# Key rows saved three times and loaded by three transfers, batch 1's projections inside the attention loop, padding blocks written before the last batch is routed

## Chip, cores and metric

The kernel runs on 1 core of one Trainium2 chip. The metric is device time in microseconds (us) of one execution; lower is better. The engines are named as the profile names them: PE (TensorE matmul), PEld (its weight loads), DVE (VectorE), ACT (ScalarE), POOL (GpSimd), SP (SyncE). A q behind a name (SPq, ACTq) is the sequencer that issues transfers.

## The reference, cut to what matters

One transformer layer on x of shape 4 x 512 x 128, 16 heads of 8 dimensions, then a mixture of 8 experts with 2 chosen for each token.

```python
x = x + attention(layernorm(x))      # q = x wq; k, v through a latent; rope on q and k;
                                     # block mask: page of 32 keys <= page of the query; softmax; wo
x = x + moe(layernorm(x))

scores = softmax(x @ gate_w.T)
_, sel = top_k(scores + expert_bias, 2)
order = argsort(sel_flat, stable=True)           # rows sorted by expert
routed = x[order // 2] * top_scores_sorted
h = silu(routed @ w1[e]) * (routed @ w3[e])      # HIDDEN = 352, e is the expert of the row
out[order // 2] += h @ w2[e]
```

## The kernel before

The work has three stages. All five engines run instruction lists that were written out by hand; the two lists STEPS and LAST_STEPS, made by `steps()` and `last_steps()` from the table in `stages()`, give the order of named pieces of work, and every engine walks through the same lists and emits its own part of each piece. A wait is always on a semaphore, and each engine runs strictly in order.

**Preparation.** For a batch of 512 tokens `norm_stats` (DVE) and `deviation` (POOL) give mean and deviation, `norm` or `normalise` writes the normalised tokens, PE transposes them (`turn_x`), ACT copies the transpose to xT, and PE multiplies it by the weights. Queries and keys are rotated (DVE, `rotate`, `rotate_late`) and then split into three bf16 parts whose sum is the fp32 value: three POOL operations (L423, L430, L435) and two ACT casts (`round_part0`, `round_part1`). A part has 128 rows, (dimension, head), of 512 tokens. Matmuls over heads need another layout, so that SP saves each part to HBM (`save_part`, q_dram and k_dram) and loads it back into the tile stack as rows of one dimension each (`load_stack`). A product of three parts by three parts needs nine rows for each dimension: queries (3 transfers of 24 rows, each row from the next part) and keys (the same part on three rows; 9 transfers of 8 rows, L304). Batch 0 and 1 are both prepared ahead of the loop, with their query parts on DVE (`split_queries`) and the key parts on POOL and ACT (`split`); batches 2 and 3 are prepared inside the loop by the pieces x, project, round0, round1.

**Attention loop.** A unit u is four heads of one batch; there are 16 units, four for each batch, and 4 steps per unit. In step g PE computes the scores whose maxima are needed (L1024, eleven matmul groups for each unit; DVE reduces each at L699) for unit g // 4, and, two units later, the scores again with the maxima as further rows (L1047), whose exponentials ACT takes (L540); PE then multiplies them by the values (L1063). So the first two units of maxima (steps 0 to 7) run without any exponentials beside them. The maxima of a unit are split into parts (DVE, L708 to L714), transposed on PE, copied (L721), and SP loads them into the stack (`load_shift`, L328). Projections, the output projection, the second norm and the routing of a batch (attn, out, norm2, turn, logits, choose, scale, ranks) are put into steps by the table in `stages()`.

**Experts.** Each token's two rows, scaled, are scattered by POOL to rows_dram (`send_rows`, L460), sorted by expert, and 39 blocks of 128 rows are worked through. EARLY = 16 blocks hold rows of the first three batches only; they run while batch 3 is routed (LAST_STEPS). A table of the blocks' first rows and experts is computed on DVE (`early_table`, `late_table`). For each block SP loads 128 rows (`load_block`, L372), PE transposes them, multiplies by w1 and w3 (`up`, L1151), transposes the hidden values and multiplies by w2 (`down`, L1168); ACT copies, DVE takes products (L910) and results (L915), and POOL scatters the result to y_dram (`send_result`, L486) from a ring of four buffers y_rows. `keep_where` (DVE, L904) waits for the result sent four blocks earlier. After the last rows of each expert a padding block of 128 rows is written, four by SP (`pad_even`, L358) and four by ACT (`pad_odd`, L588), and load_block(16) waits for all of them. At the end SP loads the results of each batch (L387, 8 transfers) and DVE adds them (L952, L954).

What is queued behind what matters in three places. SP starts with the saves and loads of batch 0 and 1 in one list (L309 to L322), where x of batch 2 comes behind all loads of batch 0 and the mask rows. DVE's piece ("stats", 2) stands in step 2 and waits for that x. POOL sends eight rows transfers of batch 3 in one piece, and the results of the blocks stand behind them.

## Time and profile before

| | us |
|---|---|
| median of 3 runs | 399.81 |
| lowest and highest | 396.84, 400.31 |
| the profiled execution | 397.14 |
| its span in the profile | 395.0 |

The span is what the rows below are timed in (0 to 395.0); 2.1 us of the profiled execution lie around it. The mean granted clock of PE over the span was 0.869 of full speed. In a row of the timeline the first number is the start, the second the time to the end of the last of the merged instructions, x8 their count, and the brackets give the idle time of that engine ahead of it and who ended it.

### The profile page before, as it was taken

What the parts mean: (1) busy time and instruction counts of PE and PEld (TensorE: products, weight loads), DVE (VectorE), ACT (ScalarE), POOL (GpSimd) and SP (SyncE); (2) the same over time, 40 slices, a digit from 0 to 9 for tenths busy, and PEclk for the clock granted to TensorE, in tenths of its full rate; (3) what the DMA queues carried; (4) which work ended last, traced back from release to release, by engine and by line L of the source; (5) the groups of instructions that cost most, each with busy time, mean ns of one, the idle gap of its engine ahead of it and who ended that gap; (6) DMA issues with size and microseconds to landing.
All of it is one profiled execution on the core that took longest, in us unless ns stands there. A gap on an engine that the chain in (4) does not pass through costs nothing.

```text
span 395.0 us, 6388 instructions
## 1 busy us (share of the span) xinstructions
PE 300.1 (76%) x1884; PEld 166.5 (42%) x1884; DVE 234.4 (59%) x705; ACT 163.6 (41%) x329; POOL 116.0 (29%) x124
## 2 busy tenths in 40 slices
PE   3764256978889896798858888869968699999920
PEld 1331022324435442344423343226845578778710
DVE  4549186678777888778786874613457133433405
ACT  1101000545447564465563655735652245444400
POOL 1413041135023410254002440430416444434420
PEclk9968556779999999899978996687997899999975
DMA  7024835321023113177000700011213322122028
GB/s 222 32 83 146 233 135 157 91 59 43 32 92 121 44 43 91 37 199 257 10 2 15 189 1 3 28 42 26 53 37 76 86 55 56 47 62 63 20 72 247
DMA packets 28888, 32.65 MB, mean 83 GB/s; under 512 B 4986, under 2 KB 26621, under 8 KB 28127
## 3 DMA queue, kind: packets, MB, share of 16 engines
q1 hardware_dynamic: 20936, 22.69, 20.1%
q10 hardware_dynamic: 5648, 5.34, 4.9%
q0 software_dynamic: 2272, 4.22, 3.3%
q8 instruction: 16, 0.26, 0.3%
q14 instruction: 16, 0.13, 0.1%
HBM read 23.64 MB, written 9.46 MB: 84 GB/s over the span
## 4 chain that ended last, share of the span: by engine, by line
PE 51%; DVE 20%; SPq 9%; DMA 9%; issue 6%; POOL 3%; ACT 1%; ACTq 1%; POOLq 0%; DVEq 0%
PE ps_b L1151 11%; DVE negmax L699 8%; PE ps_o L1063 7%; PE ps_a L1024 7%; PE ps_b L1047 6%; PE ps_a L1168 6%; SPq L304 4%; PE ps_a L1162 3%; DMA k_dram<-parts 2%; POOL rows_dram L460 2%; DMA stack<-shiftT 2%; PE ps_m L1071 2%; PE ps_m L992 2%; PE ps_b L988 2%; SPq L298 2%
## 5 line engine op out<-in xcount | busy, mean ns | idle before, releaser
L699 DVE TENSOR_REDUCE negmax<-ps_a 128x1 f32<-128x512 f32 (+3 forms) x176 | 108.3, 640 | 27.7 <-PE ps_a L1024 25.8
L540 ACT ACTIVATE work<-ps_b 128x1024 f32<-128x1024 f32 (+3 forms) x128 | 83.8, 703 | 85.7 <-PE ps_b L1047 85.0
L1024 PE MATMUL ps_a<-stack 96*128 96x512 bf16 (+3 forms) x256 | 69.9, 331 | 27.6 <-DVE negmax L699 24.3
L1047 PE MATMUL ps_b<-stack 99*128 99x512 bf16 (+3 forms) x256 | 61.5, 328 | 2.7 <-ACT work L540 1.9
L1151 PE MATMUL ps_b<-stack 128*128 x156 | 56.7, 488 | 1.1 <-ACT stack L594 0.7
L1024 PEld LDWEIGHTS ps_a<-stack 96*128 96x128 bf16 x256 | 22.3, 101 | 81.8 <-DVE negmax L699 63.7
L486 POOL DMA_INDIRECT y_dram<-stack x39 | 38.2, 980 | 54.6 <-DVE stack L915 45.0
L460 POOL DMA_INDIRECT rows_dram<-rows,place x32 | 31.2, 974 | 76.9 <-DVE place L810 68.1
L1063 PE MATMUL ps_o<-work,v_aug 128*32 128x128 f32 (+3 forms) x512 | 52.3, 484 | 0.0
L910 DVE TENSOR_TENSOR stack<-ps_b,stack 128x352 f32<-128x352 f32 x39 | 20.5, 525 | 26.9 <-ACT stack L600 26.6
L1168 PE MATMUL ps_a<-stack 128*128 (+1 forms) x234 | 33.9, 283 | 0.0
L1151 PEld LDWEIGHTS ps_b<-stack 128*128 128x128 f32 x156 | 28.6, 205 | 11.6 <-issue 4.0
L600 ACT ACTIVATE stack<-ps_b 128x352 f32<-128x352 f32 x39 | 18.1, 463 | 35.9 <-PE ps_b L1151 35.9
L1047 PEld LDWEIGHTS ps_b<-stack 99*128 99x128 bf16 x256 | 24.2, 105 | 19.6 <-issue 7.8
L1168 PEld LDWEIGHTS ps_a<-stack 128*128 128x128 f32 (+1 forms) x234 | 30.5, 199 | 0.2 <-issue 0.2
L904 DVE COPY stack<-stack 128x1 uint32<-128x1 uint32 x39 | 6.0, 153 | 34.5 <-DMA y_dram<-stack 32.7
L1162 PE MATMUL ps_a<-eye,stack 128*128 128x128 f32 (+1 forms) x117 | 20.0, 281 | 4.7 <-DVE stack L915 4.7
L1162 PEld LDWEIGHTS ps_a<-eye,stack 128*128 128x128 f32 (+1 forms) x117 | 14.8, 140 | 15.9 <-DVE stack L910 6.4
L606 ACT COPY stack<-ps_a 128x384 f32<-128x384 f32 x39 | 18.5, 474 | 5.0 <-PE ps_a L1162 5.0
L1063 PEld LDWEIGHTS ps_o<-work,v_aug 128*32 128x32 f32 x512 | 10.4, 112 | 18.8 <-issue 14.9
L594 ACT COPY stack<-ps_o 128x128 f32<-128x128 f32 x39 | 10.4, 266 | 18.3 <-PE ps_o L1129 13.4
L423 POOL TENSOR_TENSOR split_area<-split_area 128x512 f32<-128x512 f32 x6 | 7.6, 1268 | 33.6 <-DVE split_area L692 21.4
(147 smaller groups left out, 315.3 us busy)
## 6 DMA issues: line engine op xcount, KB each, us to landing
stack<-k_dram SPq DMA_DIRECT2D x27, 128.0 KB
stack<-q_dram SPq DMA_DIRECT2D x9, 384.0 KB
stack<-L_ffn_w ACTq DMA_DIRECT2D x2, 1408.0 KB, 15.8
stack<-rows_dram SPq DMA_DIRECT2D x39, 64.5 KB
stack<-y_dram SPq DMA_DIRECT2D x8, 256.0 KB, 4.8
k_dram<-parts SPq DMA_DIRECT2D x12, 128.0 KB, 1.8
q_dram<-parts SPq DMA_DIRECT2D x12, 128.0 KB, 1.8
stack<-c_qrows SPq DMA_DIRECT2D x3, 384.0 KB
```

The source lines that it names most:

```text
L460: nc.gpsimd.indirect_dma_start(out=rows_dram, out_offset=bass.IndirectOffsetOnAxis(ap=place[:, k, j:j + 1], axis=0), in_=rows[:, k, j, :], ...
L486: nc.gpsimd.indirect_dma_start(out=y_dram, out_offset=bass.IndirectOffsetOnAxis(ap=where[:, k, :], axis=0), in_=y_rows[:, k, :], in_offset ...
L540: nc.scalar.activation(prob[:, v % 2, 2 * j:2 * j + 2, 0:n], ps_b2[:, j, :, 0:n], ACT.Exp, scale=SCALE).then_inc(exp_done, 1)
L606: nc.scalar.copy(hidT[:, n % 2, :], ps_a[:, n % 2, 0:HP]).then_inc(hidT_copied, 1)
L699: nc.vector.tensor_reduce(to[:, a:a + nh, qt], ps_a[:, m % 2, 0:nh * P * (qt + 1)].rearrange("p (a k) -> p a k", a=nh), AXX, ALU.max, nega ...
L910: nc.vector.tensor_tensor(hid[:, n % 2, :], ps_b[:, 2 * (n % 2) + 1, 0:HID], gate[:, n % 2, :], ALU.mult).then_inc(hid_done, 1)
L1024: last = nc.tensor.matmul(ps_a[:, m % 2, a * keys:(a + 1) * keys], qs(b, h, qt * P, P, SHIFT_ROW), ks(b, h, 0, keys, SHIFT_ROW), start=Tru ...
L1047: last = nc.tensor.matmul(ps_b2[:, j, a, 0:T - kt * P], ks(b, h, kt * P, P, ROWS), qs(b, h, kt * P, T - kt * P, ROWS), start=True, stop=True)
L1063: last = nc.tensor.matmul(ps_o[a * AUG:(a + 1) * AUG, kt * P:T], v_aug[:, b % 2, c:c + AUG], prob[:, v % 2, a, 0:T - kt * P], start=kt == ...
L1151: last = nc.tensor.matmul(ps_b[:, 2 * (n % 2) + w, 0:HID], blkT[:, n % 2, :], w13[w][:, ds(of[n], 1), :], start=True, stop=True)
L1162: last = nc.tensor.transpose(ps_a[0:nj, n % 2, j * P:(j + 1) * P], hid[:, n % 2, j0:j0 + nj], eye[:])
L1168: last = nc.tensor.matmul(ps_a[:, n % 2, HP:HP + E], hidT[0:nj, n % 2, j * P:(j + 1) * P], w2_sb[0:nj, ds(of[n], 1), j, :], start=(j == 0) ...
```

## The change

- **Keys.** Each key part is saved three times by one transfer (k_dram gets one more dimension of three copies; the source is read with a repeated dimension), and the stack is loaded by 3 transfers of 24 rows, as for the queries. For batch 0 the three saves and the six loads of the keys are issued by ACT; the queries stay on SP.
- **Batch 1** is no longer prepared ahead of the loop. POOL normalises it, PE transposes it into ps_m, and its four projections stand in step 0 and 1, with the splits of queries and keys on POOL and ACT, as for batches 2 and 3. Pieces of batches 2 and 3 move to later steps; x of batch 2 is loaded ahead of the mask rows of batch 1, and ("stats", 2) moves from step 2 to 5.
- **Routing of batch 2** comes up to two steps earlier (ranks from 67 to 65), its second norm is on DVE; choose is cut in choose and pick, scale in two halves.
- **Padding.** As soon as batch 2 is counted SP writes 640 zero rows (PADS = T + P) behind each expert's rows, 8 transfers, before the first block is loaded; batch 3's rows are sent over them afterwards. The pads of SP and ACT in the last stage go.
- **Last stage.** Batch 3's ranks come after 6 blocks instead of 9; its rows are sent in four pieces with blocks between them; one function makes both tables. The results' ring y_rows has 8 buffers in place of 4.
- **End.** y_dram is laid out so that a partition's four tokens of a batch lie together; one transfer loads a batch, SP two of them and ACT two.

```diff
+PADS = T + P
+YRING = 8
...
-        k_dram = nc.dram_tensor("k_dram", (NB, PARTS, P, T), BF16, kind="Internal").ap()
+        k_dram = nc.dram_tensor("k_dram", (NB, PARTS, PARTS, P, T), BF16, kind="Internal").ap()
...
+        def save_part(queue, b, w, part):
+            if w == 0:
+                queue.dma_start(q_dram[b, part], parts[:, b % 2, 0, part, :]).then_inc(parts_saved[b][0], 16)
+            else:
+                own = parts[:, b % 2, 1, part, :].unsqueeze(1).to_broadcast([P, PARTS, T])
+                queue.dma_start(k_dram[b, part].rearrange("k p t -> p k t"), own).then_inc(parts_saved[b][1], 16)
+        def load_stack(queue, b, w, cols, loaded):
+            for j in range(PARTS):
+                src = (q_dram[b], k_dram[b, j])[w].rearrange("k (d h) t -> (k d) (h t)", d=D)
+                to = (q_stack, k_stack)[w][j:SHIFT_ROW:STEP, b % RING, cols]
+                queue.dma_start(to, src[:, cols]).then_inc(loaded, 16)
...
-            for b in range(2):
-                for part in range(PARTS):
-                    sp.wait_ge((part0_done, part1_done, part2_done)[part], b + 1)
-                    save_part(b, 1, part)
...
+            for part in range(PARTS):
+                sp.wait_ge(q_step, (2, 4, 5)[part])
+                save_part(sp, 0, 0, part)
+            sp.wait_ge(parts_saved[0][0], 16 * PARTS)
+            load_stack(sp, 0, 0, first, group0_loaded)
+            load_stack(sp, 0, 0, others, stack_loaded[0])
+            sp.dma_start(x_sb[:, tiles(2), :], x_tiles[:, tiles(2), :]).then_inc(x_loaded[2], 16)
+            mask_rows(1)
...
+            def pad(e):
+                sp.wait_ge(rows_counted, 1)
+                row = sp.value_load(free_row[0:1, e:e + 1], min_val=e * REGION, max_val=(e + 1) * REGION - PADS)
+                sp.dma_start(rows_dram[ds(row, PADS), :], c_pad).then_inc(pad_saved, 16)
...
             def load_block(n):
...
+                if n in FIRST_OF_TABLE:
+                    i = FIRST_OF_TABLE.index(n)
+                    sp.wait_ge(table_ready, 2 * i + 1)
+                    sp.wait_ge(rows_sent, 16 * 2 * QT * (NB - 1 + i))
...
+            for e in range(NE):
+                pad(e)
             for n in range(4):
                 load_block(n)
...
+            for b in (0, 2):
+                load_results(sp, b)
...
-            split(1)
-            normalise(2)
-            split(2)
-            split(3)
...
+            for b in range(1, NB):
+                if b > 1:
+                    deviation(b)
+                normalise(b)
+                split(2 * b - 1)
+                split(2 * b)
             for b in range(NB - 1):
                 second_deviation(b)
-                second_norm(b)
-                send_rows(b)
+                if b < NORMS_BY_POOL:
+                    second_norm(b)
+                for j in range(QT):
+                    send_rows(QT * b + j)
...
             round_part0(0)
+            save_keys(0)
             copy_v(0)
             round_part1(0)
-            copy_xT(1, ps_o[:])
-            round_part0(1)
-            copy_v(1)
-            round_part1(1)
+            save_keys(1)
+            save_keys(2)
+            act.wait_ge(parts_saved[0][1], 16 * PARTS)
+            load_stack(act, 0, 1, first, group0_loaded)
...
-                if n >= 4:
-                    dve.wait_ge(y_sent[k], n // 4 * 16)
+                if n >= YRING:
+                    dve.wait_ge(y_sent[n % YRING], n // YRING * 16)
...
-SAVE_AFTER = {2: 2, 3: 3, 4: 6, 5: 7}
-LOAD_AFTER = {2: 4, 3: 5, 4: 8, 5: 9}
+SAVE_AFTER = {1: 0, 2: 0, 3: 3, 4: 4, 5: 7, 6: 8}
+LOAD_AFTER = {1: 1, 2: 1, 3: 5, 4: 6, 5: 9, 6: 10}
...
-    at += [(2, "stats", 2), (12, "stats", 3)]
+    at += [(5, "stats", 2), (16, "stats", 3)]
...
-    order, m = [], 0
+    order, m = [("x", 1), ("others", 0), ("project", 4), ("project", 5)], 0
...
```

The diff leaves out the rest of the table in `stages()` and the renamed helpers; the order of the instructions that comes of it is shown at three places. The first is ACT at the start of the program, before: a copy of xT of batch 1 from ps_o follows directly on the casts of batch 0's keys.

```order
L514 COPY xT<-ps_o 128x512
L521 CAST parts<-split_area 128x512
L532 COPY v_aug<-ps_m 128x64x8
L525 CAST parts<-split_area 128x512
L514 COPY xT<-ps_o 128x512
```

ACT at the same place in the changed kernel (L286 is the threefold save, L292 the load of keys, for the first four heads and then for the other twelve):

```order
L521 CAST parts<-split_area 128x512
L286 DMA k_dram<-parts 128x3x512
L532 COPY v_aug<-ps_m 128x64x8
L525 CAST parts<-split_area 128x512
L286 DMA k_dram<-parts 128x3x512 x2
L292 DMA stack<-k_dram 24x2048 x3
L514 COPY xT<-ps_m 128x512
L292 DMA stack<-k_dram 24x6144 x3
```

The copy of xT of batch 1 now stands behind the saves, their landing, and three loads. The second place is PE at the start. Before, the transposes (L975), projections (L988) and values (L997) of batch 1 stand ahead of the first maxima (L1024):

```order
L988 MATMUL ps_b<-xT,w_proj 128x512 x4
L997 MATMUL ps_m<-w_proj,xT 128x128 x4
L975 MATMUL ps_o<-eye,xn 128x128 x4
L988 MATMUL ps_b<-xT,w_proj 128x512 x4
L997 MATMUL ps_m<-w_proj,xT 128x128 x4
L1024 MATMUL ps_a<-stack 128x512 x4
```

PE in the changed kernel (L972 batch 0's projections, L976 batch 1's, L1008 maxima):

```order
L972 MATMUL ps_b<-xT,w_proj 128x512 x4
L981 MATMUL ps_m<-w_proj,xT 128x128 x4
L962 MATMUL ps_m<-eye,xn 128x128 x4
L976 MATMUL ps_m<-xT,w_proj 128x512 x2
L1008 MATMUL ps_a<-stack 128x512 x4
L1008 MATMUL ps_a<-stack 128x384
L976 MATMUL ps_m<-xT,w_proj 128x512 x2
```

Two of batch 1's four projections still stand ahead of the first maxima, two come after the fifth; all four use one bank, ps_m, in turn with DVE. The third place is SP after the last load of maxima (shiftT), before:

```order
L328 DMA stack<-shiftT 3x16x128 x6
L371 TENSOR_LOAD first_rows
L372 DMA stack<-rows_dram 128x129
```

and in the changed kernel (one pad of eight, and the first block's load behind all of them):

```order
L331 DMA stack<-shiftT 3x16x128 x5
L359 TENSOR_LOAD free_row
L360 DMA rows_dram<-c_pad 16x5160
L370 TENSOR_LOAD first_rows
L371 DMA stack<-rows_dram 128x129
```

Eight pads of 640 rows now stand on SP's queue ahead of the first block's load.

## Rows read from the trace of the kernel before

**Rows 1.** Busy time by stretch: PE, PEld, DVE, ACT, POOL (instructions), PEclk, DMA share, GB/s.
```profile
33.00:67.40 34.40, 15.59 (x43) 5.29 (x43) 21.77 (x48) 0.58 (x1) 6.64 (x7) 0.59 0.60 180
```

**Rows 2.** Timeline of the start: start, length, engine, line, operation [idle before <-releaser].
```profile
18.29 1.15 POOL L435 TENSOR_TENSOR parts<-split_area,parts 128x512 bf16<-128x512 f32 x1 [0.90 <-ACT parts L525]
...
20.27 0.12 POOL L469 MEMSET v_aug<- 128x32 f32 x1
...
21.06 0.43 SPq L292 DMA_DIRECT2D k_dram<-parts  x1
21.44 1.11 DVE L663 TENSOR_SCALAR xn<-x_sb,moments,rstd 128x128 f32<-128x128 f32 x4
...
22.87 5.85 SPq L304 DMA_DIRECT2D stack<-k_dram  x9
23.76 0.58 ACT L514 COPY xT<-ps_o 128x512 f32<-128x512 f32 x1 [5.61 <-PE ps_o L975]
...
24.39 5.95 PE L988 MATMUL ps_b<-xT,w_proj 128*128 128x512 f32 x8 [0.67 <-ACT xT L514]
...
26.57 0.69 DVE L670 TENSOR_TENSOR split_area<-ps_b,rope 128x512 f32<-128x512 f32 x1 [4.02 <-PE ps_b L988]
```

**Rows 3.** Timeline of the two units of maxima without exponentials, DVE and POOL.
```profile
35.98 4.99 DVE L699 TENSOR_REDUCE negmax<-ps_a 128x1 f32<-128x512 f32 x8
...
49.78 0.88 DVE L649 BATCH_NORM_STATS2 stats<-x_sb 128x6 f32<-128x128 f32 x4 [8.81 <-DMA x_sb<-L_attn_x]
...
51.04 2.08 DVE L699 TENSOR_REDUCE negmax<-ps_a 128x2 f32<-128x512 f32 x3
...
52.40 3.17 POOL L409 TENSOR_SCALAR xn<-x_sb,moments,rstd 128x128 f32<-128x128 f32 x4
...
54.12 0.69 DVE L699 TENSOR_REDUCE negmax<-ps_a 128x1 f32<-128x512 f32 x1
...
64.97 0.74 DVE L708 CAST shift<-negmax 128x16 bf16<-128x16 f32 x1
```

**Rows 4.** Timeline of SP's queue: the loads of maxima of units 3, 4, 5.
```profile
95.19 0.80 SPq L328 DMA_DIRECT2D stack<-shiftT  x1
...
104.99 0.72 SPq L328 DMA_DIRECT2D stack<-shiftT  x1
...
117.86 0.75 SPq L328 DMA_DIRECT2D stack<-shiftT  x1
```

**Rows 5.** Timeline around a split of maxima, POOL beside DVE.
```profile
79.60 1.26 POOL L423 TENSOR_TENSOR split_area<-split_area 128x512 f32<-128x512 f32 x1
79.78 1.12 DVE L710 TENSOR_TENSOR shift_rest<-negmax,shift 128x16 f32<-128x16 f32 x1
```

**Rows 6.** Timeline of the loop's end and the first block.
```profile
250.76 1.09 POOL L460 DMA_INDIRECT rows_dram<-rows,place  x1 [16.02 <-DVE place L810]
...
261.37 0.59 ACT L547 COPY heads_sb<-ps_o 128x512 f32<-128x512 f32 x1 [0.55 <-PE ps_o L1063]
...
263.18 42.06 SPq L372 DMA_DIRECT2D stack<-rows_dram  x15
...
267.37 2.71 PE L1151 MATMUL ps_b<-stack 128*128 x4 [0.74 <-ACT stack L594]
```

**Rows 7.** Timeline of batch 3's routing among the blocks.
```profile
300.46 4.39 ACTq L588 DMA_DIRECT2D rows_dram<-c_pad  x4
...
311.84 0.15 DVE L904 COPY stack<-stack 128x1 uint32<-128x1 uint32 x1 [5.50 <-DMA y_dram<-stack]
```

**Rows 8.** Busy time in 2 us of that stretch, columns as in rows 1.
```profile
310.00:312.00 2.00, 0.00 (x0) 0.00 (x0) 0.16 (x2) 0.04 (x1) 0.99 (x1) 1.00 0.62 117
```

**Rows 9.** Chain that ended last: first products of blocks 14 and 38.
```profile
317.79 1.19 PE ps_b L1151 x4
...
372.74 1.20 PE ps_b L1151 x4
```

**Rows 10.** Timeline of the end: loads of the results.
```profile
381.26 5.36 SPq L387 DMA_DIRECT2D stack<-y_dram  x8
```

358 lines of the change are left out of this document (153 added, 205 removed).

## The prediction

> **What bounds the kernel now.** I read the busy times by stretch first, then the timeline of the slowest-looking stretches, then the waits there.
>
> The first thing to see is that the start is not bound by any engine. From 33.0 to 67.4 us PE is busy 15.6 of 34.4 us, ACT 0.6, and DVE 21.8; the clock granted to PE is 0.59 on average, so it ran mostly at its lower level of 1.2 GHz, after idle stretches [rows 1]. In these 34 us the kernel computes two units of maxima, whose eleven reductions need 4.99 + 2.08 = 7.07 us each [rows 3]. What ends last is a chain through transfers: SP issues nine transfers of 8 key rows in 5.85 us, one every 0.65 us [rows 2], and DVE, having begun with maxima at 35.98 and reduced eight by 40.97, waits 8.81 us for x of batch 2, whose load lies behind everything else on SP's queue [rows 3].
>
> In the loop's middle PE and DVE take turns, and a unit takes 9.80 us where nothing is added and 12.87 us where three projections are [rows 4]. The loop's last steps belong to PE and ACT, since no maxima are left.
>
> The expert stage runs from the first product at 267.37 [rows 6] to the last at 372.74 [rows 9]: 105.4 us for 38 intervals. Undisturbed, an interval takes (372.74 - 317.79) / 24 = 2.29 us [rows 9], so 38 of them need 87.0 us, and 18.4 us went to the routing of batch 3 and what it blocks: ACT's queue issues four pads over 4.39 us, and DVE stands 5.50 us waiting for a result that POOL sends only after eight rows transfers [rows 7].
>
> **The change, term by term**, against the profiled execution (397.14 us: span 395.0 and 2.1 around it). The median of the runs shown, 399.81, lies 2.7 us above it.
>
> A. Start. The third key part ends on POOL at 18.29 + 1.15 = 19.44 [rows 2]. ACT saves it three times. The single save took 22.87 - 21.06 = 1.8 us from issue to the next load [rows 2]; threefold bytes put it between 1.8 and 3 x 1.8 = 5.4 us, and I take 3.2, nearer to the row since most of a small transfer is latency (estimate): 22.7. Three issues at 0.65 end at 24.7, and only then does ACT copy xT of batch 1. POOL is free at 20.27 + 0.12 = 20.4 and needs 3.17 us for the four normalisations [rows 3] where DVE needed 1.11 [rows 2]; from the end of DVE's (22.55) to the copy (23.76) it took 1.2 us [rows 2]. So the transposes are ready at 20.4 + 3.2 + 1.2 = 24.8: both conditions meet there. The copy takes 0.58 (25.4). From the end of the copy to the end of the first rotation it was 24.34 to 27.26, 2.9 us [rows 2]; two projections through one bank, one after the other, take 5.8: DVE begins with maxima at 31.2 instead of 35.98.
>
> Unit 0 then has 7.07 us of maxima and two more projections. Unit 1 before had transposes and two projections among its maxima and ran from 54.12 to 64.97, 10.85 us, so that they cost 10.85 - 7.07 = 3.8 [rows 3]. Unit 0 ends at 31.2 + 7.1 + 3.8 = 42.1; its split takes 54.12 - 53.12 = 1.0 (43.1); unit 1 has 7.07 and the statistics, 51.04 - 49.78 = 1.3, and ends at 51.4 instead of 64.97. **A = -13.6.** What must not be late: the other twelve heads at 43.1 and x of batch 2 at about 47. The key and query rows of batch 0 are 2 x 72 x 16 KB = 2.36 MB, x is 0.26 MB; from 22.7 at the 180 GB/s of [rows 1] they are there at 37. Bounds: -16 if PE is at its higher clock in these projections (some 2 us), -8 if half of the old wait comes back.
>
> B. Loop. Transposes and two projections of batch 2, formerly in unit 1, move to steps with scores. A projection costs (12.87 - 9.80) / 3 = 1.0 us there [rows 4]; with the transposes as a third, **B = +3** (from 2, transposes hidden, to 3.8, what they cost in unit 1). The split of batch 1's queries, formerly five DVE operations at the start, goes to POOL and ACT beside maxima: nothing, as ACT is busy 0.6 us there [rows 1]. Batch 3's keys are loaded four steps later, some 10 us, and so beside the expert weights; I take nothing, since about 10 us remain before use, and at most 1 more.
>
> C. First block. The ranks of batch 2 come two steps of 9.80 / 4 = 2.45 us earlier, -4.9; DVE takes over four normalisations (1.1, as in rows 2) and the gate's input among maxima (estimated 0.9), which delays it by 2. The rows are placed at 250.76 - 4.9 + 2.0 = 247.9 instead of 250.76 [rows 6], and with 263.18 - 250.76 = 12.4 for sending them [rows 6] the first block could be loaded at 260.3. But eight pads stand ahead on SP: four took 4.39 us to issue [rows 7], eight some 9, done at 257; and 8 x 640 x 516 B = 2.64 MB must move. A stretch of 2 us in which the last of the pads moved, with rows beside them, shows 117 GB/s at a DMA share of 0.62, 189 GB/s if full [rows 8]: 14.0 us, to 261.9. The load then lands a little behind, and from load to first product it was 4.2 us [rows 6]: 264.5 to 266.1. The last copy of heads, 261.37 [rows 6], is itself 2 us later by DVE's work and earlier by what ACT no longer waits. **C = -1**, between -3 (pads hidden) and +6 (117 GB/s: 22.6 us).
>
> D. Expert stage. The ranks of batch 3 come after 6 blocks instead of 9, pads on ACT and SP go, rows are sent in four pieces, eight result buffers let DVE run ahead of POOL. Removed are the wait of 5.50, and ACT's 4.39 [rows 7]: between 5.5 and 9.9 if nothing took their place. The table is still one stretch of DVE work, and with the ranks three blocks closer to their inputs PE waits for the choice instead; I take **D = -7**, between -2 and -10.
>
> E. End. Eight issues took 5.36 us [rows 10], 0.67 each. A batch now needs one, on two queues at once; the bytes stay. **E = -1** (-0.5 to -2.5).
>
> Sum: -13.6 + 3 - 1 - 7 - 1 = -19.6, so 377.5; as the median of before lies above its profiled execution, I say 378.
>
> **A rule against it.** While POOL ran an addition from 79.60 to 80.86, DVE's small subtraction at L710 took 1.12 us [rows 5], almost to POOL's end. The change puts batch 1's normalisation and two splits on POOL beside DVE's maxima: 3.17 + 2 x (1.26 + 2 x 1.15) = 10.3 us [rows 2, 3, 5]. The Trainium skill, "SBUF — State Buffer", section "Who interferes with whom", states that a VectorE instruction with two SBUF inputs waits for a GpSimd instruction that reads SBUF, since they share a port, and that tensor_reduce does not. By that rule the row is such a wait, and the maxima, which are tensor_reduce, would not be touched; two or three small subtractions would, for 2 to 3 us. Without the rule the row alone leaves open whether the maxima are slowed as well, which is a rival below.
>
> **Rivals.**
> 1. The start stays bound by transfers: the twelve heads' loads come at half the 180 GB/s, 2.6 MB in 29 us, at 52. Unit 1 then starts 9 us later than my 43.1, and A is -4.6: 387. For it speaks that the queue was late before; against it that only 0.60 of the DMA time was used there [rows 1].
> 2. The expert stage keeps its loss: POOL still sends eight rows transfers and all results, and DVE's table still stands in one piece. D = 0: 385. Against it: a result may now lag eight blocks, 18 us, not four.
> 3. POOL's 10.3 us beside DVE are lost in full: 388. Against: three maxima took 2.08 and eight 4.99 with and without POOL near them [rows 3].
> 4. The slower side: pads. 2.64 MB from HBM to HBM on the queue of the first block's load is a transfer that no row shows at this size; if it ran at half the lowest rate shown, 58 GB/s, it would take 45.5 us, to 293.4, the first product would come at 297.6, 30.2 us late, and the time would be 397.1 - 18.6 + 30.2 = 409. It decides below 78 GB/s: then the pads eat the 18.6 us of the other terms. Against it speaks that they are in 16 pieces of 20 KB, and the 117 GB/s of small ones.
>
> That the change doesn't do what it says has no room: the order of instructions shows each part.
>
> **Chances.** My forecast 0.70; rival 1 0.12; rival 2 0.08; rival 3 0.04; rival 4 0.06, of which two thirds are slow enough to lose. A measurement of this kernel can tell about 1%, 4 us, from no change (its runs spread from 396.84 to 400.31). So faster 0.94, same 0.02, slower 0.04. The range takes the likeliest's own bounds, which will not all fall one way (366 with the lower halves of A, D and C together), and goes up to rivals 1 to 3: 366 to 389.
>
> **What would show it.** Right: DVE's first maximum near 31, no wait on x in the first two units, the second split near 51; the first block's product 12 us earlier than before, all told; first to last product near 98 us. Wrong: DVE or PE waiting for stack loads at unit 1 (rival 1), DVE's waits for y_dram as long as before (rival 2), reductions above 0.7 us (rival 3), SP's first rows load landing long after its issue (rival 4).

## The result, and where the time went

| | before | changed |
|---|---|---|
| median, all runs beside each other (us) | 400.06 (4 runs) | 394.11 (4 runs) |
| lowest and highest | 396.84, 401.87 | 391.05, 396.83 |
| ratio of the two, 95% interval | | 0.989 [0.984, 0.994] |
| profiled execution, span | 397.14, 395.0 | 391.05, 389.2 |

The change is worth 1.1%, some 6 us; 378 was forecast, and 394 lies outside the range. The runs of one kernel differ with the mean clock that PE was granted: the changed kernel took 391.05 us at 0.876 of full speed and 396.83 at 0.844. Every stage time below is read from one profiled execution, which for the changed kernel is its fastest run, so that a difference is only used here where a wait or an operation in it explains it. Here and in the table of the experiments the ratio leaves out runs more than 1.5% above the fastest of their kernel, while the median holds all runs.

The five terms of the forecast can be read off the starts of four operations: the second split of maxima, the last split, and the first and the last product of a block. (A split is the four small DVE operations L708 to L714 behind the maxima of a unit.) The second split and the first product stand in the rows further below and in [rows 3] and [rows 6]; the last split and the last product, before and changed, are:

```profile
238.06 0.17 DVE L708 CAST shift<-negmax 128x16 bf16<-128x16 f32 x1
...
372.58 1.35 PE L1151 MATMUL ps_b<-stack 128*128 x4
```

```profile
241.21 0.17 DVE L708 CAST shift<-negmax 128x16 bf16<-128x16 f32 x1
...
366.18 1.35 PE L1132 MATMUL ps_b<-stack 128*128 x4
```

| stage | before | changed | difference | forecast |
|---|---|---|---|---|
| A: to the second split | 64.97 | 54.51 | -10.5 | -13.6 |
| B: second to last split (units 2 to 15) | 173.1 | 186.7 | +13.6 | +3, and 2 under C |
| C: last split to first product | 29.3 | 26.5 | -2.8 | -3 (-1 with the 2 in the loop) |
| D: first to last product | 105.2 | 98.5 | -6.8 | -7 |
| E: last product to the end | 22.4 | 23.0 | +0.6 | -1 |

C and D came, A came for the most part; the loop took all of A back. The timeline of the changed kernel's start (start, length, engine, line, operation, idle time before and who ended it) shows what answers to [rows 3]:

```profile
31.26 3.23 DVE L699 TENSOR_REDUCE negmax<-ps_a 128x1 f32<-128x512 f32 x5
...
33.69 1.91 PE L976 MATMUL ps_m<-xT,w_proj 128*128 128x512 f32 x2
...
39.24 3.10 DVE L699 TENSOR_REDUCE negmax<-ps_a 128x1 f32<-128x384 f32 x5
...
41.40 1.92 PE L981 MATMUL ps_m<-w_proj,xT 128*128 128x128 f32 x8
...
44.60 1.15 POOL L432 TENSOR_TENSOR parts<-split_area,parts 128x512 bf16<-128x512 f32 x1 [2.00 <-ACT parts L525]
44.60 1.17 DVE L710 TENSOR_TENSOR shift_rest<-negmax,shift 128x16 f32<-128x16 f32 x1
...
49.42 0.86 DVE L654 BATCH_NORM_STATS2 stats<-x_sb 128x6 f32<-128x128 f32 x4
...
54.51 0.34 DVE L708 CAST shift<-negmax 128x16 bf16<-128x16 f32 x1
```

The first maximum stands at 31.26 (31.2 was forecast), and the statistics have no wait for x in front of them, where it was 8.81 us before. What is missing to 51.4 is in unit 0: two projections through one bank hold DVE from 34.49 to 39.24, the values of batch 1 follow on PE for 1.92 us, and a subtraction of the split runs 1.17 us beside POOL's.

In the loop one number per unit is enough, the distance from a split to the next (unit 1 to unit 15; starts of L708):

```
        1     2     3     4     5     6     7     8     9     10    11    12    13    14    15
before  11.81 14.60 13.94  9.81 12.86 12.15 11.19 10.47 15.53 10.76 11.20 11.65 16.14  9.99 12.80
changed 10.11 14.76 11.17 13.89 12.63 14.51 13.14 11.41 14.76 12.03 11.20 16.66 15.75 10.01 14.78
```

Units 2 to 7 take 80.1 in place of 74.5 us (+5.6), units 8 to 11 49.4 in place of 48.0 (+1.4), unit 12 5.0 more, and units 13 to 15 40.5 in place of 38.9 (+1.6, of which 2.0 in unit 15, where batch 2's routing now stands). The largest single piece is unit 12. Its timeline, SP's, ACT's and PE's part:

```profile
166.86 1.15 ACTq L571 DMA_DIRECT2D stack<-L_ffn_w  x2
...
175.37 2.21 SPq L292 DMA_DIRECT2D stack<-k_dram  x3
...
184.01 0.17 DVE L708 CAST shift<-negmax 128x16 bf16<-128x16 f32 x1
...
186.70 0.60 PE L1008 MATMUL ps_a<-stack 96*128 96x512 bf16 x1 [3.03 <-DMA stack<-k_dram]
...
187.40 0.69 DVE L699 TENSOR_REDUCE negmax<-ps_a 128x1 f32<-128x512 f32 x1 [2.60 <-PE ps_a L1008]
```

Batch 3's keys are issued at 175.37, behind 2.9 MB of expert weights (from 166.86), and PE waits until 186.70, 11.3 us after the issue. Three windows of that stretch (columns as in [rows 1]) show both halves of the price:

```profile
175.00:178.00 3.00, 2.89 (x26) 1.80 (x24) 2.82 (x5) 2.21 (x4) 0.00 (x0) 1.00 1.06 389
...
184.00:187.00 3.00, 0.30 (x1) 0.10 (x1) 0.70 (x4) 0.00 (x0) 0.00 (x0) 0.96 0.29 93
187.00:190.00 3.00, 3.00 (x8) 0.85 (x7) 1.50 (x3) 1.21 (x2) 0.00 (x0) 0.50 0.02 5
```

The DMA engines are full at 175 to 178 (share 1.06, 389 GB/s), nearly all engines stand at 184 to 187, and then PE is granted 0.50, its level of 1.2 GHz, after the idle stretch. PE was ready for the keys at 186.70 - 3.03 = 183.67, 8.3 us after their issue; that was the margin. A second piece recurs in several splits: POOL's operation ahead, DVE's small one beside it, PE waiting for the split.

```profile
69.34 1.15 POOL L427 TENSOR_TENSOR split_area<-split_area,parts 128x512 f32<-128x512 f32 x1 [1.98 <-issue]
69.47 1.05 DVE L710 TENSOR_TENSOR shift_rest<-negmax,shift 128x16 f32<-128x16 f32 x1
...
71.00 0.24 PE L1017 MATMUL ps_m<-eye,shift 128*48 128x128 bf16 x1 [1.82 <-DVE shift L714]
...
121.33 1.26 POOL L420 TENSOR_TENSOR split_area<-split_area 128x512 f32<-128x512 f32 x1
121.47 1.15 DVE L708 CAST shift<-negmax 128x16 bf16<-128x16 f32 x1
...
123.30 0.24 PE L1017 MATMUL ps_m<-eye,shift 128*48 128x128 bf16 x1 [1.59 <-DVE shift L714]
```

Undisturbed such an operation takes 0.17 us. Beside the one at 44.60 there are four of 0.74 to 1.15 us in the loop (69.47, 80.44, 106.96, 121.47), 3.4 us more than undisturbed. Before there were two, 1.5 us more than undisturbed: the cast of the second split itself (0.74 us at 64.97 [rows 3], behind a POOL operation that started at 64.42) and the subtraction of [rows 5]. So their number doubled, and the loss by them grew by 1.9 us. The first block:

```profile
248.83 9.91 SPq L360 DMA_DIRECT2D rows_dram<-c_pad  x8
...
256.94 0.96 POOL L459 DMA_INDIRECT rows_dram<-rows,place  x1 [0.30 <-issue]
...
263.38 4.91 SPq L371 DMA_DIRECT2D stack<-rows_dram  x5
...
267.73 2.71 PE L1132 MATMUL ps_b<-stack 128*128 x4 [0.74 <-ACT stack L594]
```

POOL's last rows transfer ends at 257.90, and the first block is loaded 5.5 us later, since the rows land behind the pads; before, POOL's last rows transfer ended at 260.69 and the load came 2.5 us later, at 263.18 [rows 6]:

```profile
259.74 0.95 POOL L460 DMA_INDIRECT rows_dram<-rows,place  x1 [0.30 <-issue]
```

The end of the changed kernel, where [rows 10] showed eight loads:

```profile
374.91 0.90 SPq L304 DMA_DIRECT2D stack<-y_dram  x2
374.94 0.97 ACTq L304 DMA_DIRECT2D stack<-y_dram  x2
380.62 0.69 DVE L943 TENSOR_TENSOR x_sb<-x_sb,stack 128x512 f32<-128x512 f32 x1 [9.17 <-DMA stack<-y_dram]
...
383.78 0.69 DVE L943 TENSOR_TENSOR x_sb<-x_sb,stack 128x512 f32<-128x512 f32 x1 [0.41 <-DMA stack<-y_dram]
```

The first addition comes 5.7 us after the first issue; before it was 4.05 us (385.31 after 381.26):

```profile
385.31 0.69 DVE L952 TENSOR_TENSOR x_sb<-x_sb,stack 128x512 f32<-128x512 f32 x1 [7.46 <-DMA stack<-y_dram]
```

### The profile page after: what moved, and what is told of

Same layout as the page of the kernel before. It is cut to its first block, busy times and chain, and to the rows that moved or that the text cites. A ratio compares the mean times of both kernels' runs of the same rounds, so it can differ in the third digit from the quotient of the medians.

```text
span 389.2 us, 6383 instructions
## 1 busy us (share of the span) xinstructions
PE 298.2 (77%) x1884; PEld 166.7 (43%) x1884; DVE 231.1 (59%) x708; ACT 165.8 (43%) x331; POOL 120.0 (31%) x127
## 4 chain that ended last, share of the span: by engine, by line
PE 52%; DVE 24%; DMA 8%; issue 6%; POOL 5%; ACT 2%; SPq 1%; POOLq 0%; DVEq 0%; ACTq 0%
PE ps_b L1132 11%; DVE negmax L699 9%; PE ps_a L1008 7%; PE ps_b L1031 6%; PE ps_o L1047 6%; PE ps_a L1149 6%; PE ps_m L976 4%; PE ps_a L1143 3%; DMA stack<-k_dram 3%; DMA stack<-y_dram 2%; POOL rows_dram L459 2%; DMA rows_dram<-rows,place 1%; DVE shift L708 1%; PE ps_m L1069 1%; DVE shift_rest L710 1%
## 5 line engine op out<-in xcount | busy, mean ns | idle before, releaser
L1008 PE MATMUL ps_a<-stack 96*128 96x512 bf16 (+3 forms) x256 | 72.3, 342 | 17.4 <-DVE negmax L699 12.8
L1132 PE MATMUL ps_b<-stack 128*128 x156 | 55.0, 476 | 0.7 <-ACT stack L594 0.7
L459 POOL DMA_INDIRECT rows_dram<-rows,place x32 | 31.2, 976 | 76.7 <-DVE place L812 52.5
L1008 PEld LDWEIGHTS ps_a<-stack 96*128 96x128 bf16 x256 | 22.8, 103 | 72.6 <-DVE negmax L699 52.2
L486 POOL DMA_INDIRECT y_dram<-stack x39 | 38.3, 982 | 49.6 <-DVE stack L893 29.3
L1047 PE MATMUL ps_o<-work,v_aug 128*32 128x128 f32 (+3 forms) x512 | 51.4, 476 | 0.1
L1149 PE MATMUL ps_a<-stack 128*128 (+1 forms) x234 | 33.0, 278 | 0.0
L1132 PEld LDWEIGHTS ps_b<-stack 128*128 128x128 f32 x156 | 27.5, 196 | 9.9 <-issue 1.8
L1149 PEld LDWEIGHTS ps_a<-stack 128*128 128x128 f32 (+1 forms) x234 | 29.7, 195 | 0.2 <-issue 0.2
L420 POOL TENSOR_TENSOR split_area<-split_area 128x512 f32<-128x512 f32 x7 | 8.8, 1264 | 38.6 <-DVE split_area L692 36.4
L1143 PEld LDWEIGHTS ps_a<-eye,stack 128*128 128x128 f32 (+1 forms) x117 | 14.6, 138 | 13.6 <-issue 5.9
L976 PE MATMUL ps_m<-xT,w_proj 128*128 128x512 f32 x24 | 16.6, 782 | 4.4 <-DVE split_area L692 1.7
L692 DVE TENSOR_TENSOR split_area<-ps_m,rope 128x512 f32<-128x512 f32 x12 | 8.3, 692 | 19.1 <-PE ps_m L976 19.1
L1047 PEld LDWEIGHTS ps_o<-work,v_aug 128*32 128x32 f32 x512 | 10.4, 111 | 18.7 <-issue 13.6
```

The costliest lines, as they stand in the source:

```text
L459: nc.gpsimd.indirect_dma_start(out=rows_dram, out_offset=bass.IndirectOffsetOnAxis(ap=place[:, k, j:j + 1], axis=0), in_=rows[:, k, j, :], ...
L486: nc.gpsimd.indirect_dma_start(out=y_dram, out_offset=bass.IndirectOffsetOnAxis(ap=where[:, k, :], axis=0), in_=y_rows[:, k, :], in_offset ...
L976: nc.tensor.matmul(ps_m[:], w_proj[:, n % 4], xT[:, n // 4 % 2, :], start=True, stop=True).then_inc(bank_filled, 1)
L1008: last = nc.tensor.matmul(ps_a[:, m % 2, a * keys:(a + 1) * keys], qs(b, h, qt * P, P, SHIFT_ROW), ks(b, h, 0, keys, SHIFT_ROW), start=Tru ...
L1047: last = nc.tensor.matmul(ps_o[a * AUG:(a + 1) * AUG, kt * P:T], v_aug[:, b % 2, c:c + AUG], prob[:, v % 2, a, 0:T - kt * P], start=kt == ...
L1132: last = nc.tensor.matmul(ps_b[:, 2 * (n % 2) + w, 0:HID], blkT[:, n % 2, :], w13[w][:, ds(of[n], 1), :], start=True, stop=True)
```

## Experiments

All start from the changed kernel and keep the computation. Ratios are to the kernel before, on the same chip; the stage columns are A (second split), B, C, D, E as above, and the clock is the mean granted to PE, each from one profile.

| run | median | ratio [95%] | A | B | C | D | E | clock |
|---|---|---|---|---|---|---|---|---|
| changed | 394.11 | 0.989 [0.984, 0.994] | 54.5 | 186.7 | 26.5 | 98.5 | 23.0 | 0.876 |
| e1 keys earlier | 395.01 | 0.978 [0.970, 0.985] | 54.9 | 191.5 | 26.3 | 99.1 | 23.1 | 0.844 |
| e2 weights later | 395.80 | 0.992 [0.989, 0.995] | 55.0 | 190.7 | 26.5 | 98.6 | 23.1 | 0.864 |
| e3 pads behind loads | 395.09 | 0.989 [0.984, 0.993] | 55.1 | 191.3 | 23.4 | 103.0 | 23.3 | 0.843 |
| e4 casts moved | 390.57 | 0.976 [0.970, 0.982] | 53.6 | 187.5 | 26.8 | 98.5 | 23.2 | 0.871 |
| e5 = e1 + e4 | 385.24 | 0.969 [0.963, 0.976] | 54.1 | 181.1 | 27.0 | 98.4 | 23.2 | 0.883 |
| e6 one pad per block | 396.01 | 0.997 [0.993, 1.002] | 54.8 | 187.3 | 23.6 | 106.2 | 23.2 | 0.855 |
| e7 batch 3 as before | 390.22 | 0.982 [0.975, 0.988] | 54.5 | 178.9 | 26.8 | 99.1 | 23.1 | 0.874 |
| e8 = e5 + e6 | 385.36 | 0.963 [0.954, 0.972] | 53.6 | 180.7 | 23.3 | 102.5 | 23.1 | 0.886 |
| e9 = e10, two pads per block | 379.28 | 0.948 [0.941, 0.956] | 54.1 | 181.1 | 23.5 | 94.8 | 23.1 | 0.885 |
| e10 = e7 + casts | 384.30 | 0.963 [0.957, 0.969] | 54.1 | 180.3 | 26.9 | 98.9 | 23.1 | 0.870 |
| e11 = e10, one queue | 385.92 | 0.967 [0.959, 0.975] | 54.0 | 179.2 | 27.2 | 99.0 | 21.5 | 0.883 |
| e12 four buffers | 397.63 | 0.998 [0.994, 1.002] | 54.7 | 191.0 | 27.5 | 102.4 | 23.4 | 0.856 |
| e13 = e9 + one queue | 379.18 | 0.941 [0.933, 0.949] | 54.4 | 180.1 | 23.5 | 98.9 | 21.3 | 0.875 |
| e14 = e13, casts as changed | 381.87 | 0.947 [0.939, 0.954] | 55.5 | 181.0 | 23.4 | 99.0 | 21.6 | 0.875 |

**e1, keys one unit earlier.**

```diff
-LOAD_AFTER = {1: 1, 2: 1, 3: 5, 4: 6, 5: 9, 6: 10}
+LOAD_AFTER = {1: 1, 2: 1, 3: 5, 4: 6, 5: 9, 6: 9}
```

> The changed kernel with batch 3's keys loaded one unit earlier, right behind its queries. Theory (the wait is made by the late place of this load on SP): in the changed kernel the loads were issued at 175.37, after the first weights of the experts had been issued at 166.86, and PE idled 3.03 us for them at 186.70 and then ran at the low clock for some 7 us, so that from the split of unit 11 to that of unit 12 it took 16.7 us where the kernel before took 11.65. Here the wait goes, that distance is 11 to 12 us, and the time falls by 4 to 5 us, to about 389.5 (ratio to before 0.975). Rival (the loss is only moved: the rows and pads ahead of the first block set its time): the distance shrinks, the first product stays within 1 us of 267.7, and the time within 1.5 us of 394.

Unit 12 took 11.66 us: the wait is gone. The time did not show it: the median of all six runs, 395.01, is no lower than the changed kernel's, and the interval of the ratio overlaps that of the changed kernel. In the profiled run PE had 1.2 GHz from 155 to 173 and from 206 to 228, and other units were longer. Nor does every run lose the 5 us without the edit. Of the six profiles with the keys at the changed place, four show the wait, with 16.2 to 17.1 us for unit 12 (changed, e2, e4, e12), and two show 0.4 us of wait and 11.65 us (e3, e6). With the keys one unit earlier unit 12 takes 11.65 or 11.66 us in eight profiles (e1, e5, e7, e8, e10, e11, e13, e14) and 12.54 in e9, and the longest wait for them is 0.8 us of PEld (e8).

**e2, weights one unit later.**

```diff
-    at += [(41, "experts", 1), (57, "experts", 2), (68, "table", 0)]
+    at += [(45, "experts", 1), (57, "experts", 2), (68, "table", 0)]
```

> The changed kernel with the load of w1 and w3 one unit (four steps) later; the keys of batch 3 stay where they are, issued at about 175.4. Theory (the keys were late because 2.9 MB of weights stood ahead of them in the same engines): without the weights ahead they land some 5 us after their issue, at 181, before they are needed at 184; unit 11 to unit 12 takes 11 to 12 us, and the time falls 4 to 5 us as with the keys earlier. Rival (issued too late whatever else moves): PE still waits 2 us or more for them, and the time falls by less than 1.5 us.

The rival's numbers came. But the weights were not behind the keys, as I had meant, but beside them, which the timeline shows.

```profile
179.35 2.21 SPq L292 DMA_DIRECT2D stack<-k_dram  x3
...
179.73 1.32 ACTq L571 DMA_DIRECT2D stack<-L_ffn_w  x2
...
191.09 0.40 PE L1008 MATMUL ps_a<-stack 96*128 96x512 bf16 x1 [3.44 <-DMA stack<-k_dram]
```

Keys issued 0.4 us ahead of the weights were waited for until 11.7 us after their issue, as late as those issued behind them (11.3). Being first in time on one queue did not help against the other queue. How long such a load takes without the weights can be read in e7, where PE waited for batch 2's keys, the same 1.2 MB with no weights on the way:

```profile
122.22 2.20 SPq L292 DMA_DIRECT2D stack<-k_dram  x3
...
131.02 0.38 PE L1008 MATMUL ps_a<-stack 96*128 96x512 bf16 x1 [0.43 <-DMA stack<-k_dram]
```

That is 8.8 us from issue to use (8.9 in e10), and more than the margin of 8.3. So the weights made 2.5 us of the lateness, and without them the keys would still have come about half a microsecond late (an estimate from these two numbers). What so little costs is seen in e3 and e6, with a wait of 0.4 us: unit 12 stayed at 11.65. It is the weights on top of a thin margin that made the 5 us.

**e3, pads behind the first four loads.**

```diff
-            for e in range(NE):
-                pad(e)
             for n in range(4):
                 load_block(n)
+            for e in range(NE):
+                pad(e)
```

> The changed kernel with the eight pads behind the loads of the first four blocks on SP. Theory (the pads delay the landing of the rows): in the changed kernel the last rows transfer ended on POOL at 257.90 and the first block was loaded at 263.38, 5.5 us later; in the kernel before it was 2.5 us. Here the gap is 2.5 us, the first product comes 3 us earlier, near 264.8, and the time falls by 2 to 3 us, to about 391.5. Rival (the last heads and the transposes set the first product): the load comes earlier but the first product moves by less than 1 us, and the time too; or the pads, now beside the loads of blocks 4 to 8, cost there what was gained, and first to last product grows from 98.6 to 101 us.

C fell from 26.5 to 23.4, as the theory says, and D rose from 98.5 to 103.0, as the rival says: the eight pads now stand ahead of the load of block 4, and two intervals between products became 8.12 and 5.31 us. The gain was given back.

**e4, casts moved** (four of them; the expectation says six, which is a miscount).

```diff
-(1, None, (None, None, 1, 1), (1, 1, 2, 3), 3), (2, 8, (9, 10, 11, 13), (12, 14, 15, 17), 25),
-(3, 21, (22, 23, 24, 25), (25, 27, 29, 31), 41)
+(1, None, (None, None, 1, 1), (1, 1, 2, 2), 3), (2, 8, (9, 10, 11, 13), (13, 14, 16, 17), 25),
+(3, 21, (22, 23, 24, 25), (25, 26, 29, 31), 41)
```

> The changed kernel with six of ACT's casts of parts one step earlier or later, so that POOL's split operations do not start just ahead of DVE's splits of maxima. Theory (POOL beside the small operations costs): in the changed kernel a split of maxima took about 1 us more in units 0, 2, 3 and 6 (one of its operations 1.05 to 1.17 us instead of 0.17), and PE waited for it; here three or four of these are gone, the loop is 3 to 4 us shorter, the time about 391. Rival (the split is hidden, or the POOL operations land on another operation of DVE): the time changes by less than 1 us.

Three slow operations are gone (units 0, 2 and 6), two are left (80.83 and 107.20). The split of unit 2, whose slow operation stood at 69.47, reads:

```profile
70.32 0.18 DVE L708 CAST shift<-negmax 128x16 bf16<-128x16 f32 x1
70.53 0.17 DVE L710 TENSOR_TENSOR shift_rest<-negmax,shift 128x16 f32<-128x16 f32 x1
...
71.18 0.24 PE L1017 MATMUL ps_m<-eye,shift 128*48 128x128 bf16 x1 [0.95 <-DVE shift L714]
```

PE's idle time ahead of the transpose fell from 1.82 to 0.95, and the distances of units 1, 3 and 7 from 10.11, 11.17, 13.14 to 9.00, 10.30, 11.19. The ratio went from 0.989 to 0.976, with intervals that do not overlap. The theory held in time; in this profile B itself is no shorter, since unit 2 fell into a longer stretch at 1.2 GHz (16.73 us) and unit 12 still waited for its keys. Part of the gain in time is the clock: at a mean of 0.871 a run of the changed kernel took 393.37 us, and two of e4 took 391.41 and 390.39.

**e5, keys and casts** (the diffs of e1 and e4).

> Both edits of the first round together: keys of batch 3 one unit earlier and six casts moved. Theory (the two losses are separate): unit 12's maxima take 11.7 us instead of 16.5 and the splits of units 0, 2 and 6 have no slow operation, so that from the second to the last split it takes 182 us (187.5 with the casts alone), and the time is about 386 to 387, 4 us below the casts alone (390.6). Rival (the keys' wait only stands where something later would stop the loop anyway, such as a low clock of PE): units 13 to 15 lengthen by what unit 12 saves, and the time stays within 1.5 us of 390.6.

B is 181.1 us (182 expected) and unit 12 11.65; the median is 385.24, 9 us below the changed kernel, and the intervals of the ratios are well apart. In the profiles both losses are gone and what they cost adds up; in the times the step from e4 to e5 is 5.3 us between the medians, with intervals that overlap. The margin is thin: the keys were issued at 166.29, beside the weights again, and landed 15.9 us later.

```profile
165.46 1.18 ACTq L571 DMA_DIRECT2D stack<-L_ffn_w  x2
166.29 2.27 SPq L292 DMA_DIRECT2D stack<-k_dram  x3
...
182.19 0.10 PEld L1008 LDWEIGHTS ps_a<-stack 96*128 96x128 bf16 x1 [0.41 <-DMA stack<-k_dram]
```

**e6, one pad per block.**

```diff
-            for e in range(NE):
-                pad(e)
...
                     load_block(n + 4)
+                    if n < NE:
+                        pad(n)
```

> The changed kernel with one pad behind each of the loads of blocks 4 to 11 on SP, instead of eight ahead of the first load. Theory (the pads' cost is that rows and block loads queue behind 2.6 MB): the first product keeps the 3.1 us that it gained with all pads behind the first loads (last split to first product 23.4 instead of 26.5 us), and first to last product stays near 98.5 us instead of 103.0; the time is about 391.5, 2 to 3 us below the changed kernel. Rival (a pad costs the blocks the same whenever it moves): first to last product is 101 us or more and the time within 1.5 us of the changed kernel's.

C is 23.6 as the theory says, but D is 106.2, as the rival says, and the time no better than before the change. e8 shows why.

**e7, batch 3 as before.**

```diff
-    at += [(5, "stats", 2), (16, "stats", 3)]
+    at += [(5, "stats", 2), (12, "stats", 3)]
-(3, 21, (22, 23, 24, 25), (25, 27, 29, 31), 41)
+(3, 19, (20, 21, 23, 24), (23, 25, 27, 29), 41)
-SAVE_AFTER = {..., 5: 7, 6: 8}
-LOAD_AFTER = {..., 5: 9, 6: 10}
+SAVE_AFTER = {..., 5: 6, 6: 7}
+LOAD_AFTER = {..., 5: 8, 6: 9}
```

> The changed kernel with batch 3's preparation in the steps of the kernel before (statistics 12, transposes 19, projections 20, 21, 23, 24, casts 23 to 29, loads one unit earlier); all else as changed. Theory (the loop's loss is in where batch 3's pieces were moved, the late keys among it): units 3 to 8 take 2 to 3 us less (11.17 + 13.89 + 12.63 + 14.51 + 13.14 + 11.41 = 76.75 us in the changed kernel), unit 12 takes 11.7 us, and the time is about 388. Rival (the loss comes with batch 1's and 2's pieces in the loop, wherever batch 3's stand): units 3 to 8 keep their 76.8 us within 1, only unit 12 gets shorter.

Units 3 to 8 take 72.2 in place of 76.8 us (12.05 + 13.42 + 12.87 + 12.15 + 11.18 + 10.48), unit 12 11.65, and B is 178.9, 5.8 above the kernel before and 7.8 below the changed one. Units 5 to 8, which come behind batch 2's pieces, show the same in many profiles. They take 46.7 us in the kernel before and, with batch 3 at its old steps, in e7, e9, e10, e13 and e14 (48.3 in e11). With batch 3 later they take 50.7 to 51.9 us (changed, e1, e2, e3, e6, e12), and 49.7 to 49.8 where the casts are moved as well (e4, e5, e8). So in these units batch 3's later pieces cost about 5 us, of which 2 go with the casts (the slow split at 121.47); its late keys cost up to 5.0 in unit 12. Which of the moved pieces makes the other 3 was not taken apart. In the times e7 alone is not clear of the changed kernel, since the intervals of their ratios overlap, and its profile is of its fastest run, 6 us under its median.

**e8, keys, casts and one pad per block** (the diffs of e1, e4, e6).

> Keys earlier, casts moved and one pad per block together. Theory (three separate losses): second to last split 182 us, last split to first product 23.5 us, first to last product 98.5 us; the time is about 384, 10 us below the changed kernel. Rival (any of the three was hidden behind another): the time is no better than the best of the pairs by more than 1 us.

The time equals that of e5, as the rival says: C gained 3.7 us and D lost 4.1. One interval between products was 7.79 us, and POOL stood just then:

```profile
283.91 0.58 SPq L360 DMA_DIRECT2D rows_dram<-c_pad  x1
...
287.96 0.96 POOL L459 DMA_INDIRECT rows_dram<-rows,place  x1 [6.85 <-issue]
```

The profile names no releaser here. In the program POOL waits, ahead of batch 3's first rows, until all pads have landed; the last pad was issued at 283.91, and POOL, idle for 6.85 us, went on 4.05 us after that.

**e9, two pads per block** (e10 and this diff).

```diff
                     load_block(n + 4)
+                    for e in range(2 * n, min(2 * n + 2, NE)):
+                        pad(e)
```

> Batch 3 as in the kernel before, four casts of batches 1 and 2 moved, and two pads behind each of the loads of blocks 4 to 7. Theory (pads cost in two ways: in front they delay the rows; one per block they end so late that POOL, which sends batch 3's rows only behind all pads, waited 6.85 us): here the pads are issued by the fourth block, last split to first product is 23.4 us, first to last product 98.5 to 99.5 us, the time 3 us below the same kernel with the pads in front. Rival (2.6 MB cost the blocks some 4 us wherever they move): first to last product 102 us or more and no gain of 1 us.

C 23.5, D 94.8, ratio 0.948 against 0.963 of e10, with intervals that do not overlap: pads can be hidden, if they are neither ahead of the first load nor later than the rows. D was 98.9 with the same pads in e13, and 98.9 in e10 with the pads in front. In e9's profile PE was granted 1.00 from the first to the last product, in those two 0.96, so the 4 us by which D is shorter here are the clock's.

**e10, batch 3 and casts** (e7 and the first line of e4's diff, three casts; the expectations count four).

> Batch 3 as in the kernel before and four casts of batches 1 and 2 moved; pads in front as in the changed kernel. Theory (the two losses in the loop are separate): units 0 and 2 lose their slow operation, second to last split is 177 to 179 us, last split to first product 26.7, first to last product 98.5, time 381 to 383, 2 to 4 us below batch 3 alone. Rival (the casts' gain was only a different phase of PE's clock): second to last split is longer than 179 us by what the casts save at the start, and the time stays within 1.5 us of 385 to 389, where batch 3 alone was.

Against e7 the ratio went from 0.982 [0.975, 0.988] to 0.963 [0.957, 0.969], while B in the profiles was 178.9 and 180.3. The slow operations of units 0 and 2 are gone, but the other numbers are as near to the rival's: B above 179 us, at a mean granted clock of 0.90 where e7's had 0.92, and a time within 1.5 us of 385. What the casts save is seen in the runs' times, measured on two chips, and not in this pair of profiles, and this run does not exclude the clock. e14 takes it up.

**e11, all results on one queue** (e10 and this diff).

```diff
-            if b < 2:
+            if b == 0:
                 for k in range(YRING):
...
-            for b in (0, 2):
+            for b in range(NB):
                 load_results(sp, b)
...
-            for b in (1, 3):
-                load_results(act, b)
```

> As batch 3 and casts, with all four loads of the results on SP's queue in the order of the batches, in place of two on SP and two on ACT. Theory (the end is bound by 2 MB through the DMA engines): batch 0 lands first and its additions start about 1.5 us earlier, but the last landing stays, and from the last product to the end it is 23.0 us within 0.3. Rival (two queues that share the engines hold batch 0 back, and so the end): 21 to 22 us.

E is 21.5 in place of 23.0: the rival was right.

```profile
368.18 1.93 SPq L304 DMA_DIRECT2D stack<-y_dram  x4
372.27 0.69 DVE L940 TENSOR_TENSOR x_sb<-x_sb,stack 128x512 f32<-128x512 f32 x1 [7.56 <-DMA stack<-y_dram]
...
374.15 0.69 DVE L940 TENSOR_TENSOR x_sb<-x_sb,stack 128x512 f32<-128x512 f32 x1 [0.46 <-DMA stack<-y_dram]
```

Batch 0 is added 4.1 us after the first issue instead of 5.7, and DVE then hardly waits. E was 21.3 and 21.6 in e13 and e14 too, and 22.4 to 23.4 in all others. 1.5 us are too little to show in the ratio.

**e12, four result buffers.**

```diff
-YRING = 8
+YRING = 4
```

> The changed kernel with four result buffers, as before the change, in place of eight. Theory (DVE's wait for a result that POOL had not sent was the larger part of the expert stage's gain): first to last product grows from 98.5 by 3 to 6 us, and DVE shows a wait of 3 us or more for y_dram at the routing of batch 3. Rival (sending rows in four pieces with results between them was enough): first to last product stays within 1 us of 98.5.

D grew from 98.5 to 102.4, with three waits of DVE for results on their way to y_dram:

```profile
308.34 0.15 DVE L893 COPY stack<-stack 128x1 uint32<-128x1 uint32 x1 [2.37 <-DMA y_dram<-stack]
...
311.91 0.15 DVE L893 COPY stack<-stack 128x1 uint32<-128x1 uint32 x1 [2.75 <-DMA y_dram<-stack]
...
315.75 0.15 DVE L893 COPY stack<-stack 128x1 uint32<-128x1 uint32 x1 [3.01 <-DMA y_dram<-stack]
```

PE's mean granted clock from the first to the last product was 0.97 here and 0.96 in the changed kernel, so the difference is not the clock's, and the ring carries 4 of D's 6.8 us, as the theory says.

**e13, four edits** (the diffs of e9 and e11), with the lowest ratio: 0.941 [0.933, 0.949].

> Batch 3 as in the kernel before, four casts moved, two pads per block, and all results loaded by SP. Theory (the edits act in different stages): last split to first product 23.5 us, first to last product 95 to 98, last product to the end 21.2 instead of 23.05 us; the time is 377 to 378, 1.5 to 2 us below the same kernel with results on two queues (379.28). Rival for the end (the 1.9 us of one profile were chance): 23 us from the last product and 379 or more.

E 21.3 and C 23.5 came as expected; D was 98.9, above the 95 to 98, and the median 379.18 missed the 377 to 378. It equals that of e9, whose profile had the better D by its clock; that e13 is the faster of the two is not shown. Both beat the kernel before and the changed one.

**e14, casts as changed** (e13 without e10's cast edit).

> The kernel with four edits, but with the casts of batches 1 and 2 where the changed kernel has them. Theory (a slow operation in a split delays PE, and that costs its own length and, in many runs, a stretch of PE at the low clock): the splits of units 0, 2 and 3 show an operation of 1.0 to 1.2 us again, the median time is 3 to 6 us above the kernel with the casts moved, and more of the runs have a mean clock below 0.87. Rival (the casts only shift phases of the clock): the medians differ by less than 1.5 us.

The slow operations came back in units 0 and 2 (1.06 and 1.05 us); unit 3 has one in both kernels (1.11 here, 1.12 in e13). 2.7 us between the medians lie just below the expected 3 to 6, and the intervals overlap. That more of the runs would have a low clock did not come: one of six had a mean below 0.87 in either kernel. With e4 and e10 the direction is the same three times; the size, at the best version, stays open.

## Why the prediction was wrong, by its own steps

**A** (-13.6, came -10.5): the mechanism held: the first maximum (31.26, by the steps that were named: copy of xT at 24.88, two projections of 2.9 to 3.0 us through one bank), the missing wait for x, the second split within 3.1 us. Too small were unit 0, 13.1 us against 7.1 + 3.8, since the values of batch 1 (1.92 us of PE) had no price, and the split, taken at 1.0 us, with POOL beside it.

**B** (+3, came +11.6, leaving unit 15's 2.0 to C): this is the step that failed. Its one priced part, batch 2's move out of unit 1, was not priced too low: units 2 to 4, where these pieces went, took 39.8 in place of 38.4 us (+1.5). What failed is what was put at nothing or left out, in three places. First, "Batch 3's keys are loaded four steps later ... I take nothing, since about 10 us remain before use", with "at most 1 more": the margin was 8.3 us, the keys were there 11.3 us after their issue beside the weights, and the wait with the slow clock behind it was 5.0 (gone in e5 and e7). A margin was compared with no duration, although the text itself named the weights beside it; and such a load takes 8.8 us even without them (e2). Second, only batch 2's move was priced; that batch 3's pieces move too stands in the diff of the table, and with the old steps units 5 to 8 are 5 us shorter (e7). Third, the small operations of the splits: "two or three small subtractions would, for 2 to 3 us" was worked out, and then not put into the sum. In the loop four of them were 3.4 us longer than undisturbed, before the change two were 1.5. (The second and third overlap: the splits at 106.96 and 121.47 lie in units 5 to 8.) PE's mean granted clock over B fell from 0.93 to 0.91; how much of the loss is the clock's alone, behind these waits or without them, no run separates.

The reductions, which rival 3 feared for, were not slowed by POOL: all 176 in the changed kernel are between 0.54 and 0.69 us, and before it was 0.55 to 0.69.

```profile
L699 DVE TENSOR_REDUCE negmax<-ps_a x176: 542/682/694, 31.3 to 240.5; 128x1 f32<-128x512 f32 x64, 128x1 f32<-128x384 f32 x64, 128x2 f32<-128x512 f32 x32, 128x4 f32<-128x512 f32 x16
```

(minimum, median, maximum in ns). The Trainium skill, "SBUF — State Buffer", section "Who interferes with whom", says that tensor_reduce does not contend with GpSimd, that copies and casts can, if their operands allow it, as well as instructions with two SBUF inputs, and that the one issued first keeps the port for its whole length. The trace agrees on all three: L708, a cast, took 1.15 us at 121.47 behind POOL's operation at 121.33 and ended with it (122.62 and 122.59), a subtraction did the same at 69.47, and the reductions lost nothing. The prediction had counted the subtractions alone.

**C** (-1, came -0.8 with unit 15): right, and by the mechanism given: the pads delayed the first load (e3: 3.1 us), and did not reach the upper bound. That bound, given as +6, comes to 7.3 from the prediction's own numbers (247.9 + 22.6 + 4.2 against 267.37), and the 366 of the range to 370.6 with the lower ends of A, C and D; the measured time lies on the other side, so that nothing hangs on either.

**D** (-7, came -6.8): right. e12 shows that four of it are the ring's; the rest (pads off the stage, rows in four pieces) was not taken apart.

**E** (-1, came +0.6): "on two queues at once" is the part that failed. With four loads on two queues the first batch came later, 5.7 us after the first issue; on one queue E was 21.5 (e11), 0.9 below the kernel before. The Trainium skill, "DMA: Bandwidth & Descriptors", section "Queues, rings and completion order", states that each DMA engine takes turns between its queues packet by packet. The end fits it: from 376 to 378 us the changed kernel moved 0.32 MB on SP's queue and 0.12 on ACT's, in e11 only one queue had work, and the first batch was added after 4.1 us. Batch 3's keys in the changed kernel do not fit: from 177 to 179 us ACT's queue moved 0.78 MB of weights and SP's next to nothing, though the keys had been issued there at 175.37.

**Rivals.** None came as written. The start was not bound by transfers (1), the expert stage kept its gain (2), the pads did not run slow (4). Rival 3 had the right pair of engines and the wrong operations.

## What to carry to other kernels

Where an edit moves a load closer to its use, write down its landing beside whatever else is issued at that step, and compare it with the margin; "some time remains" is no price. A table that moves pieces is to be priced piece by piece, also for those the change is not about. Small operations that feed another engine deserve a look at what runs beside them: in unit 2's split PE stood 1.82 us with a POOL operation beside it and 0.95 without.

## What the runs showed of the hardware

Keys of 1.2 MB beside 2.9 MB of weights on another queue took 11.3 us (changed, issued 8.5 us behind them), 11.7 (e2, 0.4 ahead of them) and 15.9 (e5, 0.8 behind them) from issue to use; without them it was 8.8 and 8.9 (e7, e10). After an idle stretch of PE the granted clock fell to 0.50 (187 to 190 us), and runs of one kernel were apart by up to 13 us, with the mean granted clock (e13: 372.8 at 0.899, 385.7 at 0.858).
